# Maxima of attention scores: negation moved to GpSimd, the last six tiles of a group moved into the group itself

**Trace summary.** The page is one execution under the profiler, slowest core; times in us unless marked ns, Lnnn a source line. Parts: engine busy times, 40 slices in busy tenths (PEclk is TensorE's granted clock), DMA queues, the critical chain, the costliest instruction groups (busy, mean ns, idle before and its releaser), DMA issues.

```text
span 919.1 us, 13284 instructions
## 1 busy us (share of the span) xinstructions
PE 835.3 (91%) x4876; PEld 588.9 (64%) x4876; DVE 548.5 (60%) x901; ACT 447.4 (49%) x587; POOL 330.5 (36%) x344
## 2 busy tenths in 40 slices
PE   0799898999989899988899889997989999999997
PEld 0588787877778687633433343432768888888885
DVE  5877888877346676867988888990461111112232
ACT  6867777776516132325777777878221111111110
POOL 5787888879910354610432342222010000000000
PEclk9899999999999999967999999999899999999999
DMA  7433444335247021303110111000202222234555
GB/s 187 145 114 138 161 160 158 139 144 206 111 176 242 12 80 47 104 13 94 37 33 5 36 36 33 6 1 2 93 0 92 92 92 92 91 98 152 204 188 183
DMA packets 38539, 91.86 MB, mean 100 GB/s; under 512 B 12478, under 2 KB 21438, under 8 KB 31308
## 3 DMA queue, kind: packets, MB, share of 16 engines
q1 hardware_dynamic: 38460, 91.01, 29.1%
q10 hardware_dynamic: 16, 0.01, 0.0%
HBM read 62.29 MB, written 28.45 MB: 99 GB/s over the span
## 4 chain that ended last, share of the span: by engine, by line
PE 60%; DVE 19%; ACT 7%; issue 6%; POOL 5%; DMA 1%; SPq 0%; DVEq 0%; POOLq 0%; ACTq 0%
DVE maxima L1184 8%; PE ps L1350 7%; PE ps L1351 7%; PE ps L1352 7%; PE ps L1574 6%; PE ps L1501 5%; PE ps L1368 4%; PE ps L1370 4%; PE ps L1369 4%; PE ps L1559 2%; ACT lines L850 2%; DVE ps L1055 2%; DVE ps L1051 2%; POOL w_scaled L698 2%; PE ps L1584 1%
## 5 line engine op out<-in xcount | busy, mean ns | idle before, releaser
L1184 DVE TENSOR_REDUCE maxima<-ps 128x1 f32<-128x512 f32 (+3 forms) x320 | 184.3, 630 | 29.8 <-PE ps L1507 19.6
L982 ACT ACTIVATE probs<-ps,qk_unscale 128x1024 f32<-128x1024 f32 (+1 forms) x192 | 164.2, 899 | 72.6 <-PE ps L1559 70.9
L1350 PE MATMUL ps<-xT_hi,wT 128*128 128x512 f32 x448 | 180.6, 403 | 11.7 <-DVE wT L1063 5.8
L1351 PE MATMUL ps<-xT_hi,wT 128*128 128x512 f32 x448 | 177.7, 397 | 0.0
L1352 PE MATMUL ps<-xT_lo,wT 128*128 128x512 f32 x448 | 177.6, 396 | 0.0
L1071 DVE TENSOR_TENSOR hid<-silu_g,ps 128x512 f32<-128x512 f32 (+1 forms) x56 | 38.3, 685 | 137.9 <-PE ps L1352 137.1
L806 POOL TENSOR_SCALAR_AFFINE_SELECT probs<-probs 128x256 f32<-128x256 f32 x128 | 51.5, 407 | 184.6 <-ACT probs L982 184.5
L1501 PE MATMUL ps<-stack_k,stack_q 48*128 48x512 f16 (+3 forms) x384 | 109.0, 350 | 7.1 <-DVE maxima L1184 4.8
L1350 PEld LDWEIGHTS ps<-xT_hi,wT 128*128 128x128 f32 x448 | 86.2, 192 | 32.4 <-DVE wT L1063 8.6
L864 ACT ACTIVATE silu_g<-ps 128x512 f32<-128x512 f32 x56 | 33.2, 592 | 136.2 <-PE ps L1352 136.1
L1352 PEld LDWEIGHTS ps<-xT_lo,wT 128*128 128x128 f32 x448 | 86.1, 192 | 18.7
(11 more groups left out here) (131 smaller groups left out, 1360.0 us busy)
## 6 DMA issues: line engine op xcount, KB each, us to landing
wT<-weights_split SPq DMA_DIRECT2D x35, 1024.0 KB, 4.7
weights_split<-wT SPq DMA_DIRECT2D x21, 1024.0 KB, 3.9
codes<-in_L_ffn_gate_q SPq DMA_DIRECT2D x14, 256.0 KB, 3.3
codes<-in_L_ffn_up_q SPq DMA_DIRECT2D x14, 256.0 KB, 3.8
codes<-in_L_ffn_down_q SPq DMA_DIRECT2D x14, 256.0 KB, 3.1
raw_w<-in_L_attn_qkv_w SPq DMA_DIRECT2D x4, 768.0 KB, 6.2
stack_q<-qk_rows SPq DMA_DIRECT2D x42, 64.0 KB
stack_k<-qk_rows SPq DMA_DIRECT2D x42, 64.0 KB
```

Source lines behind the costliest of these rows:

```text
L982: act.activation(probs[step % 3][pair][:, :, c:HALF], ps[:, 2 * pair:2 * pair + 2, c:HALF], ACT.Exp, scale=qk_unscale[:, 1:2]).then_inc(ex ...
L1184: dve.tensor_reduce(maxima[:, c // BANK, st, heads[0]:heads[-1] + 1:2], ps[:, side_bank(item), 0:len(heads) * width].rearrange("p (j n) -> ...
L1350: pe.matmul(bank, w[0], xT_hi[:, kt, cols], start=kt == 0, stop=False)
L1351: pe.matmul(bank, w[1], xT_hi[:, kt, cols], start=False, stop=False)
```

**Timings so far.**

- time, median of 3 runs: 919.37 us (917.96 to 920.05)
- profiled execution: its own time / its span: 920.82 / 919.1 us
- busy: PE, DVE, ACT, POOL: 835.3 (91%), 548.5 (60%), 447.4 (49%), 330.5 (36%) us
- maxima tiles (L1184, DVE): 320, 184.3 us busy, mean 630 ns
- first and last maxima tile start: 365.7 and 618.4 us
- window 478 to 510 us: busy PE, DVE, ACT, POOL: 29.31, 27.46, 23.52, 11.13 us of 32
- granted clock, windows 385 to 415 / 415 to 446 / 446 to 478 us: 0.68 / 0.81 / 1.00

**Computes.**

```python
x = x + 0.5 * ffn(layernorm(x))
# attention on layernorm(x), 32 heads of 16, rotary q and k
scores = einsum('bqhd,bkhd->bhqk', q, k) * scale
scores = scores + (1.0 - causal) * MASK_VAL
probs = softmax(scores, axis=-1)
ctx = einsum('bhqk,bkhd->bqhd', probs, v)
x = x + ctx @ out_w + out_b
x = x + 0.5 * ffn(layernorm(x))
```

**Change tried.** The negation leaves VectorE's `take_max` and becomes three GpSimd operations (scale into a float32 tile `neg_scaled`, round to float16, subtract). The turn of the lower half comes two tiles later. Tiles 34 to 39 of each group from 1 on are no longer done in the group before but in the first steps of the group itself, with `row_max` behind them and the turn of the upper half at step 2 instead of step 0. The projections hold 15 instead of 18 tiles of group 0, and the value projections 5 to 7 follow each other behind the first turn. The GpSimd work on the residual bias and the output weights moves one group and some steps later; ScalarE loads the Exp table and makes the last rotary copy behind the first `max_rows`. The kind `late_v` has no items, as LATE_V equals ST.

```diff
--- before.py
+++ after.py
@@ -140,6 +140,7 @@
 
 
         max_rows = [at(f"max_rows{half}", (178, 176)[half], [2 * GH, HALF], F16) for half in range(2)]
+        neg_scaled = at("neg_scaled", 179, [P, 2, HT, GH], F32)
         out_bias = at("out_bias", 162, [P, E], F32)
         stack_q = [at(f"stack_q{n}", kib, [P, 2, S], F16) for n, kib in enumerate((0, 16, 28))]
         stack_k = [at(f"stack_k{n}", kib, [P, 2, S], F16) for n, kib in enumerate((8, 116, 36))]
@@ -357,7 +358,9 @@
                 MAX_TILES += [(st, c, width, heads) for heads in pairs]
         NMAX = len(MAX_TILES)
         NMAX_LOW = len([tile for tile in MAX_TILES if tile[0] < HT])
-        SIDE_KINDS = ("max", "max_rows", "turn_ctx")
+        SIDE_KINDS = ("max", "max_rows", "turn_ctx", "late_v")
+        OWN = 6
+        LATE_V = ST - 0
         SIDE_BANK, SIDE_BANKS, PV_BANK = 5, 3, 4
         STEP_COLUMNS = 43
 
@@ -376,28 +379,34 @@
         leading = [("max", 0, n) for n in range(NMAX)]
         for i in range(5):
             QKV_PLAN += [("qk", 11 + i)] + leading[3 * i:3 * i + 3]
-        LED = 18
-        QKV_PLAN += [("v", 5), ("max_rows", 0, 0)] + leading[15:17] + [("v", 6)] + leading[17:LED] + [("v", 7)]
+        LED = 15
+        QKV_PLAN += [("max_rows", 0, 0)] + [("v", st) for st in range(5, ST)]
+        NEXT = NMAX - OWN
 
         def group_plan(g):
 
             columns = [HALF - first_col(half, kt) + STEP_COLUMNS for half, kt in PV_STEPS]
-            work = [("max", g + 1, n) for n in range(NMAX)] if g + 1 < GROUPS else []
-            cost = [len(MAX_TILES[n][3]) * MAX_TILES[n][2] + 64 for n in range(len(work))]
-            late = leading[LED:] if g == 0 else []
-            if late:
-                columns[:HT - 1] = [0] * (HT - 1)
+            own = [("max", g, n) for n in range(NEXT, NMAX)] if g > 0 else leading[LED:]
+            work = [("max", g + 1, n) for n in range(NEXT)] if g + 1 < GROUPS else []
+            early = HT - 1 if g == 0 else 2
+            if g > 0 and work:
+                work, own = own + work, []
+            if own:
+                columns[:early] = [0] * early
+            cost = [len(MAX_TILES[item[2]][3]) * MAX_TILES[item[2]][2] + 64 for item in work]
             plan, k = [], 0
             for n in range(NPV):
                 side = []
-                if late and n < HT - 1:
-                    side += late[n * len(late) // (HT - 1):(n + 1) * len(late) // (HT - 1)]
+                if own and n < early:
+                    side += own[n * len(own) // early:(n + 1) * len(own) // early]
+                    if g == 0 and n < ST - LATE_V:
+                        side.append(("late_v", 0, LATE_V + n))
                 while k < len(work) and (sum(cost[:k]) * sum(columns) < sum(cost) * sum(columns[:n + 1])):
                     side.append(work[k])
                     k += 1
-                    if k == NMAX_LOW + 3:
+                    if work[k - 1][1] == g + 1 and work[k - 1][2] == NMAX_LOW + 4:
                         side.append(("max_rows", g + 1, 0))
-                if n == (0 if g > 0 else HT - 1):
+                if n == (2 if g > 0 else HT - 1):
                     side.insert(1, ("max_rows", g, 1))
                 if n == 1 and g > 0:
                     side.insert(1, ("turn_ctx", g - 1, 1))
@@ -789,10 +798,31 @@
                 pool.tensor_tensor(qk_lo[i % 3][:, :], turned[i % 3][:, :], qk_hi[i % 3][:, :], ALU.subtract
                                    ).then_inc(qk_lo_ready, 1)
 
+            def negate_max(g, half):
+
+                k = 2 * g + half
+                if half == 0:
+                    pool.wait_ge(side_taken["dve"], side_count(("max", g, NMAX_LOW - 1)))
+                    top_of_row = maxima[:, 0, 0:HT, :]
+                else:
+                    pool.wait_ge(row_max_step, g + 1)
+                    top_of_row = row_max[:, :, :]
+                if g > 0:
+                    pool.wait_ge(side_taken["act"], side_count(("max_rows", g - 1, half)))
+                pool.tensor_scalar(neg_scaled[:, half, :, :], top_of_row, -1.0 / ROW_UNIT, 0.0, ALU.mult, ALU.add
+                                   ).then_inc(neg_max_ready, 1)
+                pool.wait_ge(neg_max_ready, 3 * k + 1)
+                pool.tensor_copy(neg_max[:, half, :, :, 0], neg_scaled[:, half, :, :]).then_inc(neg_max_ready, 1)
+                pool.wait_ge(neg_max_ready, 3 * k + 2)
+                pool.tensor_tensor(neg_max[:, half, :, :, 1], neg_scaled[:, half, :, :], neg_max[:, half, :, :, 0], ALU.subtract
+                                   ).then_inc(neg_max_ready, 1)
+
             by_cosine(0)
             for i in range(1, QK_UNITS):
                 by_cosine(i)
                 rope_lo(i - 1)
+                if i == QK_UNITS - 1:
+                    negate_max(0, 0)
             rope_lo(QK_UNITS - 1)
             pool.memset(v_ext[:, :, :, D:D + 1], 1.0).then_inc(v_padded, 1)
             pool.memset(v_ext[:, :, :, D + 1:32], 0.0).then_inc(v_padded, 1)
@@ -805,8 +835,10 @@
                     wait_apart(pool, exp_done, 2 * NPV * g + 2 * n + pair + 1)
                     pool.affine_select(out=tile, in_=tile, compare_op=ALU.is_ge, fill=0.0, base=0,
                                        pattern=[[0, 2], [1, P]], channel_multiplier=-1).then_inc(diag_masked, 1)
-                if kind == "score" and 1 <= g <= KT and rest == [HT + 1, 1]:
-                    c = g - 1
+                if kind == "max" and (g, rest[0]) != (0, NMAX_LOW - 1) and rest[0] in (NMAX_LOW - 1, NMAX - 1):
+                    negate_max(g, int(rest[0] == NMAX - 1))
+                if kind == "max" and 2 <= g <= KT + 1 and rest[0] == NMAX_LOW - 1:
+                    c = g - 2
                     pool.wait_ge(out_bias_loaded, 16)
                     for st in (2 * c, 2 * c + 1):
                         pool.tensor_tensor(xres[:, st, :], xres[:, st, :], out_bias[:, :], ALU.add).then_inc(bias_added, 1)
@@ -962,13 +994,12 @@
                     take_qk(i)
                     if i > 0:
                         rope_hi(i - 1)
-                    if i == QK_UNITS - 1:
-                        rope_hi(i)
-                        act.preload_act_table(ACT.Exp)
                 if kind == "norm":
                     norm_hi(ST + at_item[0], at_item[0])
                 if kind == "max_rows":
                     take_max_rows(*at_item)
+                    act.preload_act_table(ACT.Exp)
+                    rope_hi(QK_UNITS - 1)
 
             act.wait_ge(qk_scaled, 4)
             for kind, g, *rest in ATTEND:
@@ -1181,30 +1212,19 @@
                 item = ("max", g, n)
                 st, c, width, heads = MAX_TILES[n]
                 dve.wait_ge(side_ready, SIDE_AT[item] + 1)
+                if n == 0 and g > 0:
+                    dve.wait_ge(neg_max_ready, 6 * g - 5)
+                if n == NMAX_LOW and g > 0:
+                    dve.wait_ge(row_max_step, g)
                 dve.tensor_reduce(maxima[:, c // BANK, st, heads[0]:heads[-1] + 1:2],
                                   ps[:, side_bank(item), 0:len(heads) * width].rearrange("p (j n) -> p j n", n=width),
                                   AX.X, ALU.max).then_inc(side_taken["dve"], 1)
-                if n in (NMAX_LOW - 1, NMAX - 1):
-                    negate_max(g, int(n == NMAX - 1), side_count(item))
-
-            def negate_max(g, half, taken):
-
-                k = 2 * g + half
-                dve.wait_ge(side_taken["dve"], taken)
-                if half == 0:
-                    top_of_row = maxima[:, 0, 0:HT, :]
-                else:
-                    top_of_row = row_max[:, :, :]
+                if n == NMAX - 1:
+                    dve.wait_ge(side_taken["dve"], side_count(item))
+                    if g > 0:
+                        dve.wait_ge(neg_max_ready, 6 * g - 2)
                     dve.tensor_tensor(row_max[:, :, :], maxima[:, 0, HT:ST, :], maxima[:, 1, HT:ST, :], ALU.max
                                       ).then_inc(row_max_step, 1)
-                    dve.wait_ge(row_max_step, g + 1)
-                if g > 0:
-                    dve.wait_ge(side_taken["act"], side_count(("max_rows", g - 1, half)))
-                dve.tensor_scalar(neg_max[:, half, :, :, 0], top_of_row, -1.0 / ROW_UNIT, None, ALU.mult
-                                  ).then_inc(neg_max_ready, 1)
-                dve.wait_ge(neg_max_ready, 2 * k + 1)
-                dve.scalar_tensor_tensor(neg_max[:, half, :, :, 1], top_of_row, -1.0 / ROW_UNIT, neg_max[:, half, :, :, 0],
-                                         ALU.mult, ALU.subtract).then_inc(neg_max_ready, 1)
 
             dve.wait_ge(squares_summed, 1)
             dve.tensor_reduce(norm_squared[:, 0:1], ps[:, 2, 0:KT + 1], AX.X, ALU.add).then_inc(norm_taken, 1)
@@ -1512,7 +1532,7 @@
             def turn_max_rows(g, half):
 
                 item = ("max_rows", g, half)
-                pe.wait_ge(neg_max_ready, 2 * (2 * g + half) + 2)
```

(1 more changed line is left out.)

**Forecast.** The prediction saw VectorE and TensorE taking turns in a chain through both. It summed -14 (negations) + 14 (stalls) + 3 (last group) - 3 (front) to about nothing: 919.5 us, range 909 to 928.

**Effect.** The edit cost 2.3% of the run time.

| | before | after |
|---|---|---|
| median | 919.29 us (917.96 to 920.05, 4 runs) | 939.91 us (938.5 to 941.96, 4 runs) |
| ratio after / before | | 1.0228, 95% interval 1.0205 to 1.025 |
| span of the profiled execution | 919.1 us | 938.3 us |
| busy PE / DVE / ACT / POOL | 835.3 / 548.5 / 447.4 / 330.5 us | 839.7 / 538.2 / 447.2 / 341.1 us |

The kernel became 20.6 us slower, although VectorE has 10.3 us less to do. The work that moved to GpSimd is short there, and TensorE's weight load waits little less for it than before (11.9 us, against 14.1 us in the earlier trace rows). This is tile neg_scaled, then neg_max, of the kernel after: duration ns min/median/max, and the waiter in us and times.

A forecast was written before the change was run, and what follows sets the result against it.

The forecast's parts named there:

- The stall: Step 4 of seven groups, waiting for the upper half's turned rows: about 2 us each, another 14 us.
- The clock: Reverse case: stalls also lower the granted clock, 928 us; slower by over 0.2% had chance 0.42.
- -14 us: Maxima turns of seven groups: negations leaving VectorE, about 2.0 us per group, gain at most 14 us.
- nearly idle: GpSimd where the change acts: its three small operations should hide behind the lower half's later turn.
- About 3 us more in the last: Last group, before step 4: a longer stall for the upper half's rows, about 3 us more.
- The front: Group 0, net 2 to 3 us less; projections 1 us shorter, partly given back by the later copy; -3 us.

**Why the prediction was wrong.**

Some words first. The turn is TensorE's transposition of the negated row maxima, after which a copy and four transfers bring them to the scores of the second pass; for the upper half of the rows these begin at step 4. The own tiles are the last six maxima tiles of a group, which the change moved from the group before into the group itself, and with them the upper half's turn from step 0 to step 2. The middle groups are 2 to 6 of the groups 0 to 7.

The main cause of the outcome is this late turn. The upper half's rows need 4.6 us from the turn to the first score (510.65 to 515.24 us), the short steps 2 and 3 don't fill that time, and TensorE stands still for 2.1 us or more in each middle group. In four of five middle groups its granted clock fell to 0.50, the level of 1.2 GHz, late in the wait or shortly behind it, for some 6 us, which cost another 2.1 to 2.5 us. With matmuls put into the wait the kernel took 930.9 us instead of 939.9 us; with the tiles and the turn one step earlier the wait vanished and it took 930.4 us; with the own tiles alone, VectorE negating, it took 935.0 us against 918.4 us for the kernel before beside it. In the measurement of the change itself the kernel before took 919.3 us.

Two steps of the prediction failed: the lower clock behind the stalls was put at nothing in the sum, and the gain from taking the negations off VectorE was put at 14 us. Point by point:

- The stall: the prediction had step 4 start about 11 us into a group, and TensorE stall for about 2 us in each of seven groups, 14 us in all. This was right in cause and size. In group 3 step 4's first exponential came 11.1 us after the group's first (515.67 and 504.60 us), and the seven waits were 2.12 us four times, 2.13, 2.46 and 1.21 us, 14.3 us together.
- The clock: the prediction named a fall of the granted clock behind the stalls as a way to 928 us and left it out of the sum. This was the larger failure: with the waits of the full change filled by matmuls the kernel took 9.0 us less. In the middle of the kernel, from step 6 of group 1 to step 6 of group 6, a group without any wait took 28.0 us. The full change took 20.3 us more than five such groups: 11.0 us are the waits, and the other 9.3 us lie in the four groups whose clock fell. Less the 7.2 us by which the kernel before was above 28.0 us per group in the same stretch, that leaves 13.1 us. The sign was in the trace before, too: its granted clock was 0.94 to 0.95 between 478 and 573 us, and 1.00 in the windows on both sides of that.
- "-14 us" for the work taken off VectorE: its busy time fell by 10.3 us, but with only the negation moved to GpSimd (and the lower half's turn two tiles later), and GpSimd's own work on the residual bias and the output weights left in its place, only 6.8 us came back over the middle groups. That kernel took 917.5 us, not measurably different from the 919.4 us of the kernel before. Time was gained where VectorE's second negation had run beside GpSimd's operations on the bias and taken 1.20 us instead of 0.18 us. In groups 2 to 4 TensorE had idled 1.49 us there, its clock had fallen, and a group took 30.4 us; in the kernel with the negation moved all middle groups took 28.1 us. How much of this is the negation's and how much the later turn's wasn't separated. In groups 5 and 6, which lack those operations, they had taken 28.0 us already, so there the move was worth nothing. The prediction took the slow negation for the price of the negation, and called GpSimd nearly idle, although it was busy for 11.1 of 32 us and its work on the bias was what made VectorE slow. The second negation's median of 1174 ns beside a minimum of 178 ns, in the trace before, was the sign to ask what ran beside it. The Trainium skill, page "SBUF — State Buffer", section "SBUF: two separate sides", says that a VectorE operation with two inputs in SBUF and a GpSimd operation that reads SBUF exclude each other for a whole instruction. The trace agrees: VectorE's began at 481.45 us, inside the first of two GpSimd operations that began at 481.35 us and took 2.49 us together, and it ended at 482.65 us, where the first half of these is over.
- "About 3 us more in the last" group: from its first exponential to step 4 it took 12.3 us instead of 8.2 us, 4.1 us more, and as the clock stayed low behind it the stretch from step 6 of group 6 to the end of attention grew by 6.4 us.
- The front was to lose 3 us in all: 2 to 3 us at group 0, and 1 us at the projections, less what the later rotary copy gives back. It came out 1.0 us shorter up to step 6 of group 1. With the own tiles alone, the projections and ScalarE's order left as they were, it was 6.5 us shorter. So the full change gave 5.5 us back there: TensorE stood still for 4.8 us ahead of the first turn, where it had been 1.4 us. With the old plan of the projections in the full change the kernel took 942.0 us (934.6 to 943.4), no less, as another wait came up: 4.1 us for GpSimd's filling of `v_ext`, which came late behind the moved rotary copy. Which of the two moves is to blame for how much wasn't separated.

The parts measured in the two traces are -1.0 us at the front, +13.1 us in the middle groups, +6.4 us to the end of attention and +0.7 us behind it, 19.2 us between the spans.

**What to carry to other kernels.**

When work is moved later to balance the engines, measure the whole way from it to its first reader (here the maximum over both halves of a row, the negation, the turn, the copy and four transfers issued in a row: 6 us from the last tile) against the steps that lie between, not against the average step. A wait of TensorE cost its own length here and, where the clock fell, about as much again behind it: price both, and look at the granted clock around the waits that the kernel already has. Before moving an operation off an engine because its mean is long, look at its minimum; a long one may only have met something on another engine that can be moved more cheaply. Moving GpSimd's work on the bias instead of the negation wasn't tried here.

**What the runs showed of the hardware.**

- The same idle time of 2.12 us lowered the granted clock to 0.50 behind one wait and left it at 1.00 behind another, in the same kernel with the same work; periods were then 32.6 and 30.1 us. In the kernel before, an idle time of 1.49 us ahead of a turn was followed by a fall in groups 2 to 4 and by none in group 1. The times of such a kernel spread: one with these waits ran between 934.6 and 943.4 us, with a mean granted clock of 0.950 in its fastest run and 0.938 in its slowest.
- Nine matmuls of 512 columns, 2.11 us in all, in place of each wait kept the clock at 1.00 behind it in groups 1 to 5 and 7 and saved 9.0 us of the kernel's time. In group 6, where a wait of 0.42 us was left behind them, the clock fell to 0.50 all the same.
- A VectorE operation on 128x16 elements took 0.18 us alone and 1.20 us beside GpSimd's 128x512 additions.
- On GpSimd such tiny operations took 0.20 to 0.23 us each, about as short as VectorE's 0.18 us.
